# Second layer's experts on 640 places each, reached and left by indirect DMA

## Chip, cores, metric

One NeuronCore of a Trainium2 chip runs the whole program. The metric is the time of one execution on the device in microseconds.

## The reference

Two decoder layers over 16 sequences of 128 tokens, width 128. Each sub-layer is followed by a residual and a layer norm. Layer 0: a selective scan with a dense mixture of 8 experts (weights of the top two), cross attention, and routed attention. Layer 1: a selective scan, cross attention with rotary positions, and a mixture of experts with a capacity. That last part is what is changed:

```python
cap = floor(2 * 1.25 * 2048 / 8)              # 640 places per expert
logits = xt @ w_g
top_v, top_i = top_k(logits, 2)
probs = softmax(only the two chosen logits)
exp_rank = cumsum(one_hot(top_i), all first choices, then all second) - 1
exp_mask = one_hot(top_i) * (exp_rank < cap)  # later ones are dropped
exp_batches = tokens of each expert, cap rows
h = gelu(exp_batches @ c_fc); exp_out = h @ c_proj
out = sum over the token's kept choices of prob * exp_out
x = layernorm(x + out)
```

## The kernel before, in words

Activations stand as 128 features on the partitions and 512 tokens (4 sequences, one group) in the free dimension, all float32. Python unrolls a loop over the 4 groups. For each group: scan of layer 0 (`mamba(0, g)`), its norm 1, the gates, `experts(0, g)`, norm 2, attention x, norm 3, attention f (routed), norm 4, `prepare` and the scan of layer 1 (`mamba(1, g)`), norm 5, attention r, whose result goes to `res6`.

Each engine has an instruction list of its own, written out by hand (`@block.tensor`, `.scalar`, `.vector`, `.gpsimd`, `.sync`); semaphores order them. A list is worked in order, so an instruction that waits holds up those behind it.

What the steps of the prediction touch:

- **The scan loop** (`mamba`, 16 states n): VectorE scans one state (L1208), GpSimd multiplies it by its row (L331), TensorE adds the product to a sum in PSUM (`add_up`, L430), and after state 15 VectorE multiplies the sum by the gate (L1214). Rows that feed the products are copied by ScalarE into `sq` and `rs` (L930).
- **Norm 6** of a group is done one group later: TensorE subtracts the mean at the end of attention f (L691), takes the mean square behind the logits (L747), ScalarE does log and exponential, VectorE the product into `x5`, between other work (L1105). The norm of the last group stands alone behind the loop (L773, L775).
- **Work ahead**: norm, projections, convolution and step sizes of the next group's first scan are spread over the current group (`ahead_*`), in the last group too, where a fifth, unused input is loaded again.
- **Attention** (`attend`), per sequence j: TensorE makes scores (L596), VectorE their maxima (`top`, L1265), `split_tops` splits them, TensorE turns them (L605), ScalarE takes exponentials, TensorE the products (L641), VectorE divides (`over_sum`).
- **Second experts**: behind the loop the gate matmuls of all 16 tiles (L778), `top_two` on VectorE (`MAX8` L1341, index search L1345, cast L1347), ranks by two matmuls with a triangle and with ones (L787, L788) and a scan, giving a gate matrix that is zero for dropped choices. Then `experts(1, g)` for each group: for each of 8 experts, 4 slices of the hidden layer, one matmul of 512 tokens up (L536), a gelu on ScalarE (L976), one matmul down (L519); the gate of each expert is spread over the partitions by a matmul (L529), and VectorE weights and adds (L1244, L1247). Norm 7 of a group goes into the next group's experts; its store is an SP DMA.

`norm` on TensorE takes `more`, what it issues while ScalarE takes the root; without it `stay_awake(4, 4)` issues four bf16 matmuls whose result is not used.

## Time and profile before

| | us |
|---|---|
| median of 3 runs (lowest, highest) | 1871.94 (1860.98, 1873.09) |
| the profiled execution | 1874.36 |
| its span, first to last instruction | 1871.5 |
| TensorE busy | 1564.9 (84%) |
| VectorE busy | 956.7 (51%) |
| ScalarE busy | 876.1 (47%) |
| GpSimd busy | 374.7 (20%) |
| granted TensorE clock, mean | 0.951 |

In the timeline a float32 matmul has two records; rows of one kind in sequence are merged with their count, and the second number is the time in which at least one of them was busy. The bracket gives the engine's idle time before the row and what released it.

### The profile page before, as it was taken

The numbers are of one execution on the slowest core, as the hardware profiler recorded it, in microseconds if no ns is written. First come the engines' busy times: TensorE is split into PE (matmuls) and PEld (weight loads), VectorE is DVE, ScalarE is ACT, GpSimd is POOL, SyncE is SP. The second block draws the span as 40 slices with busy tenths as digits, with TensorE's granted clock in tenths as the row PEclk, the third lists the DMA queues.
The fourth block names the chain that finished last, engine by engine and source line by source line (L and its number), as shares of the span: only waits on it lengthen the run. The fifth ranks groups of instructions, "written<-read, shape, count | busy, mean of one in ns | idle before, by whom it ended". The sixth has DMA issues, their size and how long they took to land.

```text
span 1871.5 us, 21397 instructions
## 1 busy us (share of the span) xinstructions
PE 1564.9 (84%) x8440; PEld 699.8 (37%) x8472; DVE 956.7 (51%) x1353; ACT 876.1 (47%) x1460; POOL 374.7 (20%) x166
## 2 busy tenths in 40 slices
PE   3789877797898787977987878879888788899998
PEld 1234443242344332432444423324444234444343
DVE  4843346957634349567343486674324774321222
ACT  4534436545444356454343464544343744344444
POOL 0810001806300007245000054170000360000000
PEclk8999898999998998999989989999899899899999
DMA  4000000000000000000000000000200000000000
GB/s 178 6 0 1 1 1 0 1 4 6 1 1 2 1 1 0 4 6 1 0 1 1 1 1 4 7 0 1 91 1 1 0 1 1 0 0 6 6 0 11
DMA packets 3085, 16.38 MB, mean 9 GB/s; under 512 B 464, under 2 KB 976, under 8 KB 2256
## 3 DMA queue, kind: packets, MB, share of 16 engines
q1 hardware_dynamic: 2704, 10.90, 1.6%
q0 software_dynamic: 288, 4.19, 0.6%
q8 instruction: 64, 1.05, 0.2%
q14 instruction: 29, 0.24, 0.0%
HBM read 14.05 MB, written 1.05 MB: 8 GB/s over the span
## 4 chain that ended last, share of the span: by engine, by line
PE 61%; DVE 18%; ACT 8%; POOL 7%; issue 5%; DMA 0%; another core or an unknown queue 0%; DVEq 0%; POOLq 0%; ACTq 0%; SPq 0%
PE ps L536 12%; PE ps L519 12%; PE ps L618 6%; DVE arena L1208 6%; POOL arena L331 6%; PE ps L430 4%; PE ps L641 4%; PE ps L596 4%; PE ps L622 3%; DVE mx L1265 2%; DVE ps L1203 2%; ACT arena L1011 1%; POOL driven L319 1%; PE ps L357 1%; PE ps L651 1%
## 5 line engine op out<-in xcount | busy, mean ns | idle before, releaser
L976 ACT ACTIVATE arena<-ps 128x512 f32<-128x512 f32 x256 | 152.6, 597 | 279.9 <-PE ps L536 279.8
L519 PE MATMUL ps<-arena,moe_out 128*128 128x512 f32 x512 | 267.9, 605 | 12.8 <-ACT arena L976 12.8
L430 PE MATMUL ps<-arena,pw 128*128 128x512 f32 x512 | 250.8, 614 | 17.4 <-POOL arena L331 17.4
L1208 DVE TENSOR_TENSOR_SCAN arena<-dA,ps 128x1024 f32<-128x1024 f32 x96 | 219.5, 2287 | 4.6 <-ACT ps L942 1.4
L319 POOL TENSOR_TENSOR driven<-shared,b_sb 128x1024 f32<-128x1024 f32 x16 | 37.7, 2354 | 863.8 <-DVE shared L1186 863.8
L1011 ACT ACTIVATE arena<-ps 128x512 f32<-128x512 f32 (+1 forms) x256 | 136.7, 593 | 147.4 <-PE ps L622 67.4
L1244 DVE TENSOR_TENSOR arena<-ps,arena 128x512 f32<-128x512 f32 x64 | 44.3, 692 | 309.7 <-ACT arena L968 269.5
L1265 DVE TENSOR_REDUCE mx<-ps 128x16 f32<-128x2048 f32 (+1 forms) x64 | 119.1, 1866 | 119.1 <-PE ps L596 118.9
L331 POOL TENSOR_TENSOR arena<-arena,sq 128x1024 f32<-128x1024 f32 x64 | 150.6, 2353 | 64.3 <-PE ps L430 40.0
L331 POOL TENSOR_TENSOR arena<-arena,rs 128x1024 f32<-128x1024 f32 x64 | 150.5, 2352 | 15.3 <-DVE arena L1208 15.3
L519 PEld LDWEIGHTS ps<-arena,moe_out 128*128 128x128 f32 x512 | 98.6, 194 | 142.6 <-issue 122.6
L618 PE MATMUL ps<-shared 32*128 32x512 f32 (+1 forms) x512 | 137.7, 708 | 11.5 <-ACT top_rows L997 8.2
L430 PEld LDWEIGHTS ps<-arena,pw 128*128 128x128 f32 x512 | 95.9, 194 | 122.9 <-issue 78.1
L536 PE MATMUL ps<-x,moe_in 128*128 (+1 forms) x256 | 135.8, 616 | 0.0
L536 PE MATMUL ps<-even_result,moe_in 128*128 128x512 f32 x256 | 135.6, 615 | 0.0
L454 PE MATMUL ps<-bcs,sel 96*128 96x512 bf16 x160 | 63.2, 408 | 71.8 <-DVE ps L1203 29.3
L442 PE MATMUL ps<-bcs,sel 96*128 96x512 bf16 x192 | 60.9, 400 | 47.9 <-DVE arena L1208 36.8
L942 ACT ACTIVATE dA<-shared,a_neg 128x508 f32<-128x508 f32 x96 | 63.8, 712 | 64.0 <-DVE arena L1208 62.0
L596 PE MATMUL ps<-shared 32*128 32x77 f32 (+1 forms) x2048 | 76.5, 289 | 19.5 <-DVE mx L1265 10.3
L942 ACT ACTIVATE dA<-rb,a_neg 128x508 f32<-128x508 f32 x96 | 63.8, 711 | 62.0 <-DVE arena L1208 62.0
L1208 DVE TENSOR_TENSOR_SCAN arena<-ps,driven 128x1024 f32<-128x1024 f32 x32 | 73.1, 2285 | 26.2 <-POOL arena L331 26.2
L641 PE MATMUL ps<-arena,vp 77*32 77x128 f32 (+1 forms) x2048 | 69.2, 276 | 19.6 <-ACT arena L1011 19.6
(322 smaller groups left out, 2128.5 us busy)
## 6 DMA issues: line engine op xcount, KB each, us to landing
pw<-params SPq DMA_DIRECT2D x1, 2169.0 KB, 13.0
moe_in<-w_in POOLq DMA_DIRECT2D x1, 2048.0 KB, 7.9
moe_out<-w_out POOLq DMA_DIRECT2D x1, 2048.0 KB, 12.1
moe_in<-w_in SPq DMA_DIRECT2D x1, 2048.0 KB, 7.8
moe_out<-w_out SPq DMA_DIRECT2D x1, 2048.0 KB, 12.1
x_in<-x_t SPq DMA_DIRECT2D x5, 256.0 KB, 3.0
out<-even_result SPq DMA_DIRECT2D x4, 256.0 KB, 2.2
sel<-selectors SPq DMA_DIRECT2D x1, 768.0 KB, 8.6
```

Of the source, the lines that this page charges most:

```text
L331: pool.tensor_tensor(hc[:, n % 2, :, :], hs[:, n % 2, :, :], c_sb[n % 2][:, :].unsqueeze(1).broadcast_to([128, HALF, TOK]), ALU.mult).then ...
L430: mm = pe.matmul(ps[:, 4 + h, :], ident, seed[:, h, :] if n < 0 else hc[:, n % 2, h, :], start=(n < 0), stop=(n == NS - 1))
L519: mm = pe.matmul(ps[:, 2 + e % 2, :], moe_out[:, e, f, :], gelu[:, i % 4, :], start=(f == 0), stop=(f == SLICES - 1))
L536: pe.matmul(ps[:, i % 2, :], moe_in[:, e, f * 128:(f + 1) * 128], src, start=True, stop=True).then_inc(S("up"), 1)
L596: mm = pe.matmul(ps[:, first + r, i * keys:(i + 1) * keys], qm[quad(r), i, j * L:(j + 1) * L], kt[quad(r), j, at:at + keys], start=(a != "r"),
L618: pe.matmul(ps[0:keys, 4 + (k + u) % 3, :], kt[quad(r), j, at:at + keys], qm[quad(r), :, j * L:(j + 1) * L], start=True, stop=False)
L641: mm = pe.matmul(ps[quad(r), 7, i * L:(i + 1) * L], vp[0:keys, n, j, 4 * r + i, :], pt[0:keys, 4 * b + r, i * L:(i + 1) * L], start=(b == ...
L942: ins = act.activation(to[:, :, 1:], seqs(steps[:, m, :])[:, :, 1:], ACT.Exp, scale=a_neg[:, l, m, n:n + 1])
L976: act.activation(gelu[:, i % 4, :], ps[:, i % 2, :], ACT.Gelu).then_inc(S("gelu"), 1)
L1011: act.activation(pt[0:keys, u, :], ps[0:keys, 4 + k % 3, :], ACT.Exp, scale=scale).then_inc(S("exp"), 1)
L1208: dve.tensor_tensor_scan(hs[:, n % 2, :, :].rearrange("p h t -> p (h t)"), decays.rearrange("p h t -> p (h t)"), drive.rearrange("p h t -> ...
L1265: dve.tensor_reduce(mx[:, p, :].rearrange("p (r i) -> p r i", r=4), ps[:, first:first + 4, 0:4 * keys].rearrange("p r (i t) -> p r i t", i=4),
```

## The change

Each group's tokens are routed during the next group (norm 6 now ends in its first scan loop): `turn_rows` (gate logits and token rows turned to tokens on the partitions), `pick`, `choose` (top two), `count` (two matmuls), `rank` (place of each choice, carried on in `seen` from group to group). GpSimd's `scatter` writes 8 times 128 rows (token, its target row, its weight; 520 bytes) to their places in a DRAM table `slots` by indirect DMA; places beyond the table are skipped. Places are given in the order of arrival: first choices from the low end of each expert's 640, second choices from its high end. Two tables in DRAM are filled with blanks at the start. Behind the last group SP loads `slots` in four pieces, and for each expert TensorE turns 5 x 128 rows, does the 4 slices up over 640 columns, and down with the hidden rows as weights, so that tokens come out on the partitions. VectorE weights them, and GpSimd writes 5 x 128 rows to the DRAM table `choices` by indirect DMA, at (choice, token). SP loads that table, and TensorE turns and adds both choices onto the centred `x5`. The output weights are centred beforehand (`centre_out`), in the last group's attention x. The gpsimd tiles `driven` and `b_sb` share memory with the `rows` to be scattered. The last group does no work ahead any more, and its loops are unrolled in Python.

The diff, cut to what the prediction speaks of:

```diff
+        lent = sb("lent", [128, 3 * TOK])
+        driven = lent[:, 0:HALF * TOK]...
+        rows = lent[:, 0:2 * SEQ * ROW].rearrange("p (k t r) -> p k t r", k=2, t=SEQ)
+        slots = nc.dram_tensor("slots", (EXPERTS * CAPACITY, ROW), F32).ap()
+        choices = nc.dram_tensor("choices", (2 * B * L, D), F32).ap()
...
-        ORDER = (1, 2, 3, 6, 4, 5)
+        ORDER = (6, 1, 2, 3, 4, 5)
 sync:
+            sp.wait_ge(S("vector_setup"), 1)
+            sp.dma_start(slots..., blank...).then_inc(S("cleared"), 16)
+            sp.dma_start(choices..., blank...).then_inc(S("cleared"), 16)
...
-            sp.wait_ge(S("x_used"), GROUPS)
-            sp.dma_start(x_in[:, :], x_t[:, 0:TOK]).then_inc(S("x_in"), 16)
...
+            sp.wait_ge(S("scattered"), GROUPS * 2 * SEQ * 16)
+            for n, (a, b) in enumerate(((0, 1), (1, 2), (2, 4), (4, 8))):
+                sp.dma_start(xs[:, a:b, :, :]..., slots[a * CAPACITY:b * CAPACITY, :]...)
+            sp.wait_ge(S("returned"), EXPERTS * CHUNKS * 16)
+            for g in range(GROUPS):
+                for k in range(2):
+                    sp.dma_start(both[g][:, k, :, :], choices[at:at + TOK, :]...)
 gpsimd:
+            def scatter(g):
+                pool.wait_ge(S("placed"), g + 1)
+                for k in range(2):
+                    for t in range(SEQ):
+                        pool.indirect_dma_start(slots, IndirectOffsetOnAxis(ap=place[:, k, t:t + 1], axis=0),
+                                                rows[:, k, t, :], None, ...).then_inc(S("scattered"), 16)
+                    if l and g:      # ahead of the second scan
+                        scatter(g - 1)
+                        pool.wait_ge(S("scattered"), g * 2 * SEQ * 16)
...
+            scatter(GROUPS - 1)
+            for e in range(EXPERTS):
+                pool.wait_ge(S("entered"), 3 * e + 3)
+                for c in range(CHUNKS):
+                    pool.wait_ge(S("weighted"), GROUPS * EXPERTS + e * 2 + (1 if c < 3 else 2))
+                    pool.indirect_dma_start(choices, IndirectOffsetOnAxis(ap=goal[:, e, c:c + 1], axis=0),
+                                            ye[e][:, c, :], None, ...).then_inc(S("returned"), 16)
 tensor, first scan loop:
+                    if l == 0 and n == NS - 1:
+                        pe.wait_ge(S("scan"), turn * NS + NS - 1)
+                        pe.matmul(ps[:, CENTRE[6], :], W("center"), res6[:, :], ...)
+                    if l == 0 and n == NS:
+                        pe.wait_ge(S("c_copied"), turn * NS + NS)
+                        pe.wait_ge(S("squared"), norms_before(6, g) + 1)
+                        pe.matmul(ps[:, MEAN[6], :], W("mean"), sq[:, :], ...)
 tensor, attention f: 
-                    pe.matmul(ps[:, CENTRE[6], :], W("center"), res6[:, :], ...)
+                    stay_awake(4, 2)
 tensor, groups:
+                norm(2, g, ..., (lambda: turn_rows(g - 1)) if g else None)
+                norm(3, g, ..., (lambda: count(g - 1)) if g else None)
-                pe.wait_ge(S("squared"), norms_before(6, g) + 1)
-                pe.matmul(ps[:, MEAN[6], :], W("mean"), sq[:, :], ...)
 tensor, behind the groups:
+            def turn_rows(g):
+                for t in range(SEQ):
+                    pe.matmul(ps[:, 3, ...], x5[:, at:at + L], W("gate1"), ...)
+                for t in range(SEQ):
+                    mm = pe.transpose(ps[:, 2, t * D:(t + 1) * D], x5[:, at:at + L], ident)
...
+            def turn_places(e):
+                pe.wait_ge(S(f"landed..."), 16)
+                if e:
+                    pe.wait_ge(S("entered"), 3 * e - 1)
+                for c in range(CHUNKS):
+                    mm = pe.transpose(ps[:, c // 3, ...], xs[:, e, c, 0:D], ident)
+            def up(e):
+                pe.wait_ge(S("entered"), 3 * e + 2)
+                for f in range(SLICES):
+                    if i >= 2:
+                        pe.wait_ge(S("gelu"), UPS + i - 1)
+                    for h in range(2):
+                        mm = pe.matmul(ps[:, 2 + i % 2 * 2 + h, 0:WIDE], moe_in[:, e, f * 128:(f + 1) * 128],
+                                       xe[e % 2][:, h * WIDE:(h + 1) * WIDE], start=True, stop=True)
+            def down(e):
+                pe.wait_ge(S("gelu"), UPS + (e + 1) * SLICES)
+                for c in range(CHUNKS):
+                    for f in range(SLICES):
+                        mm = pe.matmul(ps[:, 6 + c // 3, ...], hidden[e % 2][f][:, c * L:(c + 1) * L],
+                                       moe_out[:, e, f, :], ...)
+            turn_places(0)
+            up(0)
+            for e in range(EXPERTS):
+                if e + 1 < EXPERTS:
+                    turn_places(e + 1)
+                    up(e + 1)
+                down(e)
...
+            for g in range(GROUPS):
+                pe.wait_ge(S(f"landed{g}"), 48)
+                for t in range(SEQ):
+                    for k in range(2):
+                        mm = pe.matmul(ps[:, g, t * L:(t + 1) * L], both[g][:, k, t, :], ident, ...)
+                pe.wait_ge(S("squared"), norms_before(7, g) + 1)
+                pe.matmul(ps[:, 4 + g, :], W("mean"), sq_of[g % 2][:, :], start=True, stop=True)
 scalar:
+                act.wait_ge(S("hc"), g * 2 * NS + NS - 1)
+                square(6, g)
+                act.wait_ge(S("hc"), g * 2 * NS + NS)
+                root(6, g)
                 ahead_square(g + 2)
...
                 norm(2, g)
+                if g:
+                    copy_rows(g - 1)
 vector:
+                if l == 0:           # end of the scan loop
+                    norm(6, g, None, x5[:, g * TOK:(g + 1) * TOK], "n6")
+                def choices_of(j):   # in attention x
+                    if g and j == 0:
+                        choose(g - 1, routes)
+                    if g + 1 == GROUPS and j:
+                        dve.wait_ge(S("moe_in1"), 32)
+                        for e in ((), (0, 1, 2), (3, 4, 5), (6, 7))[j]:
+                            centre_out(e)
-                attend("f", g, c)
+                attend("f", g, c, lambda j: rank(g - 1, routes) if g and j == 0 else None)
+            def centre_out(e):
+                weights.link(dve.tensor_reduce(mean, w, AX.X, ALU.add))
+                weights.link(dve.tensor_scalar(mean, mean, -1.0 / D, None, ALU.mult))
+                dve.tensor_tensor(w, w, mean..., ALU.add)
...
+            for e in range(EXPERTS + 1):
+                if e < EXPERTS:
+                    for b, n in enumerate((3, CHUNKS - 3)):
+                        dve.wait_ge(S("places_turned"), 2 * e + b + 1)
+                        dve.tensor_copy(xe[e % 2]..., ps[:, b, 0:n * L]).then_inc(S("entered"), 1)
+                    dve.tensor_copy(goal[:, e, :], xs[:, e, :, D]).then_inc(S("entered"), 1)
+                if e:
+                    for b, n in enumerate((3, CHUNKS - 3)):
+                        dve.wait_ge(S("down"), UPS + 2 * (e - 1) + b + 1)
+                        dve.tensor_tensor(ye[e - 1]..., ps[:, 6 + b, ...], xs[... weight ...],
+                                          ALU.mult).then_inc(S("weighted"), 1)
```

## Rows read from the trace of the kernel before

**Rows 1.** The page's chain of work that ended last, by engine and by line

```profile
PE 61%; DVE 18%; ACT 8%; POOL 7%; issue 5%; DMA 0%; another core or an unknown queue 0%; DVEq 0%; POOLq 0%; ACTq 0%; SPq 0%
PE ps L536 12%; PE ps L519 12%; PE ps L618 6%; DVE arena L1208 6%; POOL arena L331 6%; PE ps L430 4%; PE ps L641 4%; PE ps L596 4%; PE ps L622 3%; DVE mx L1265 2%; DVE ps L1203 2%; ACT arena L1011 1%; POOL driven L319 1%; PE ps L357 1%; PE ps L651 1%
```

**Rows 2.** Windows: us, busy us of PE, PEld, DVE, ACT, POOL; PEclk, DMA share, GB/s

```profile
1340.00:1400.00 60.00, 50.59 (x663) 27.14 (x665) 21.95 (x35) 25.15 (x47) 0.00 (x0) 0.91 0.08 34
1588.00:1621.00 33.00, 27.02 (x76) 15.54 (x77) 11.91 (x72) 10.76 (x15) 0.00 (x0) 0.78 0.00 0
1621.00:1864.00 243.00, 228.58 (x539) 99.34 (x538) 54.27 (x82) 113.12 (x177) 0.00 (x0) 0.97 0.01 3
```

**Rows 3.** Timeline, steady expert stage: start us, busy us, engine, line, operation

```profile
1630.91 0.38 PE L529 MATMUL ps<-bcs,sel 96*128 96x512 bf16 x1
...
1638.00 0.38 PE L529 MATMUL ps<-bcs,sel 96*128 96x512 bf16 x1
```

**Rows 4.** Timeline of TensorE behind the last group: start, busy us, line, operation

```profile
1588.47 1.13 PE L773 MATMUL ps<-res,pw 128*128 128x512 f32 x2 [0.91 <-DVE res L1524]
...
1593.57 7.00 PE L778 MATMUL ps<-pw,x 128*128 128x8 f32 x32 [2.17 <-DVE x L1105]
...
1606.83 1.02 PE L519 MATMUL ps<-arena,moe_out 128*128 128x512 f32 x2
```

**Rows 5.** Timeline, small VectorE instructions: first and last of two sequences

```profile
1272.80 0.16 DVE L1341 MAX8 heads<-den 128x8 f32<-128x8 f32 x1
...
1274.10 0.17 DVE L1405 TENSOR_TENSOR r<-heads 128x4 f32<-128x4 f32 x1
...
1444.56 0.23 DVE L1451 TENSOR_TENSOR rl<-ps,pw 128x68 f32<-128x68 f32 x1 [1.23 <-PE ps L743]
...
1447.46 0.16 DVE L1477 TENSOR_TENSOR r<-r 128x4 f32<-128x4 f32 x1
```

**Rows 6.** Timeline of GpSimd: a DMA issue and its long operation

```profile
16.67 0.54 POOL L312 DMA_DIRECT2D moe_out<-w_out  x1
...
1257.85 2.35 POOL L331 TENSOR_TENSOR arena<-arena,rs 128x1024 f32<-128x1024 f32 x1 [1.10 <-DVE arena L1208]
```

**Rows 7.** The page's DMA issues: KB each, us from issue to landing

```profile
x_in<-x_t SPq DMA_DIRECT2D x5, 256.0 KB, 3.0
out<-even_result SPq DMA_DIRECT2D x4, 256.0 KB, 2.2
```

**Rows 8.** Timeline: 128-column matmuls (start of the next), a PSUM copy

```profile
1403.05 1.05 PE L570 MATMUL ps<-pw,even_result 128*128 128x128 f32 x8
1403.94 1.02 PE L737 MATMUL ps<-sq,pw 128*128 128x512 f32 x2
...
1583.91 0.56 DVE L1300 COPY shared<-ps 128x384 f32<-128x384 f32 x1 [2.95 <-PE ps L658]
```

**Rows 9.** Timeline: end of the routed attention and of the first scan loop

```profile
1440.15 1.02 PE L691 MATMUL ps<-res,pw 128*128 128x512 f32 x2
...
1260.25 1.98 PE L430 MATMUL ps<-arena,pw 128*128 128x512 f32 x4 [1.47 <-POOL arena L331]
...
1262.27 1.23 DVE L1214 TENSOR_TENSOR yacc<-ps,sz 128x1024 f32<-128x1024 f32 x1 [4.55 <-PE ps L430]
```

**Rows 10.** Timeline of VectorE in two attentions, idle before in brackets

```profile
1354.12 1.44 DVE L1265 TENSOR_REDUCE mx<-ps 128x16 f32<-128x1232 f32 x1 [4.50 <-PE ps L596]
...
1365.53 1.44 DVE L1265 TENSOR_REDUCE mx<-ps 128x16 f32<-128x1232 f32 x1 [0.51 <-PE ps L596]
...
1421.02 2.29 DVE L1265 TENSOR_REDUCE mx<-ps 128x16 f32<-128x2048 f32 x1 [4.34 <-PE ps L596]
```

**Rows 11.** Timeline of the last norm

```profile
1864.68 0.60 ACT L810 ACTIVATE sq<-ps 128x512 f32<-128x512 f32 x1 [1.69 <-PE ps L353]
...
1865.33 1.12 PE L357 MATMUL ps<-sq,pw 128*128 128x512 f32 x2 [0.26 <-ACT sq L810]
...
1868.81 0.33 SPq L303 DMA_DIRECT2D out<-even_result  x1
```

More of the change, by code:

```diff
@@ L547, in experts @@
                         mm.then_inc(S("gates_turned"), 1)
-                    if i and f == 0 and not (count and e == 1):
+                    if i and f == 0:
                         spread(e - 1)
-                    if count and i == 7:
-                        spread(0)
-                    if l == 0 and i == 8:
+                    if i == 8:
                         pe.wait_ge(S("ctx_in"), g * 16 + 16)
@@ L719, in _ @@
                 pe.wait_ge(S("moe_in0"), 32)
-                experts(0, g, xm[:, :], lambda: pe.wait_ge(S("gates0"), g + 1))
-                norm(2, g, res[:, :], lambda: pe.wait_ge(S("res2"), g + 1))
+                experts(g, xm[:, :])
+                norm(2, g, res[:, :], lambda: pe.wait_ge(S("res2"), g + 1), (lambda: turn_rows(g - 1)) if g else None)
                 pe.wait_ge(S("n2"), g + 1)
@@ new lines, in _ @@
+            pe.wait_ge(S("moe_in1"), 32)
+            pe.wait_ge(S("weights_centred"), 2 + EXPERTS)
+            turn_places(0)
[5 more added lines that the diff above has]
+                down(e)
+            for g in range(GROUPS):
+                if g == 0:
+                    pe.wait_ge(S("entered"), 3 * EXPERTS)
+                elif g == 2:
+                    pe.wait_ge(S("gelu"), UPS + EXPERTS * SLICES)
+                pe.matmul(ps[:, g, :], W("center"), x5[:, (g + 1) * TOK:(g + 2) * TOK], start=True, stop=False)
@@ new lines, in _ @@
+            for g in range(GROUPS):
+                pe.wait_ge(S(f"landed{g}"), 48)
+                for t in range(SEQ):
+                    for k in range(2):
+                        mm = pe.matmul(ps[:, g, t * L:(t + 1) * L], both[g][:, k, t, :], ident, start=False,
+                                       stop=(k == 1 and t == SEQ - 1))
+                mm.then_inc(S("centred"), 1)
+                pe.wait_ge(S("squared"), norms_before(7, g) + 1)
+                if g == 2:
+                    pe.wait_ge(S("weighted"), GROUPS * EXPERTS + 2 * EXPERTS)
+                pe.matmul(ps[:, 4 + g, :], W("mean"), sq_of[g % 2][:, :], start=True, stop=True).then_inc(S("var"), 1)
@@ new lines, in choose @@
+            def choose(g, c):
+                dve.wait_ge(S("picked"), 3 * g + 1)
+                top_two(SEQ, c, t8)
+                dve.tensor_tensor(apart[:, 0, :], v8[:, 0:SEQ, 1], v8[:, 0:SEQ, 0], ALU.subtract).then_inc(S("pick_shift"), 1)
+                iota = W("iota").unsqueeze(1).broadcast_to([128, SEQ, EXPERTS])
+                for k in range(2):
+                    dve.tensor_scalar(apart[:, 4 + k, :], f8[:, 0:SEQ, k], float(CAPACITY), float(CAPACITY if k else -1),
+                                      ALU.mult, ALU.add)
+                    ins = dve.tensor_tensor(picks[:, k, :, :], f8[:, 0:SEQ, k:k + 1].broadcast_to([128, SEQ, EXPERTS]), iota,
+                                            ALU.is_equal)
+                ins.then_inc(S("picked"), 1)
@@ L1379, in _ @@
             ahead_norm(1)
+            dve.wait_ge(S("rest_in"), 16)
+            c.link(dve.tensor_reduce(token[:, :], W("before"), AX.X, ALU.add))
+            dve.tensor_scalar(token[:, :], token[:, :], -1.0, float(L), ALU.mult, ALU.add)
             convolve(0, 0, c)
@@ L1425, in tap @@
                         centre_weights("fp")
-                experts(0, g, c, qf[:, :], between=tap)
+                experts(g, c, qf[:, :], tap)
                 norm(2, g, None, x1[:, :], "n2")
+                if g:
+                    pick(g - 1, routes)
                 dve.wait_ge(S("k_mm_x"), g * 2 + 2)
```

433 lines of the change are left out of this document (263 added, 170 removed).

## The prediction

> **What bounds the kernel now.** I read the page's chain of work first: 61% of the span is TensorE, 18% VectorE, 8% ScalarE, 7% GpSimd, and its two largest entries, L536 and L519, are the two matmuls of the experts, 12% each [rows 1]. Then the windows: everything behind the last group takes 33 us of a slow start (granted clock 0.78) and then 243 us in which TensorE is busy 229 us at 0.97 [rows 2]. So the second layer's experts are TensorE-bound. Then the timeline there: from one gate spread to the next, one expert of one group, pass 1638.00 - 1630.91 = 7.09 us [rows 3]. In them lie eight matmuls of 512 columns and one 0.22 us spread, so one 512-column f32 matmul costs (7.09 - 0.22) / 8 = 0.86 us, in two records. All 32 pairs of expert and group would be 227 us. These pairs calculate all 8 experts for every token, and 2 of 8 are used.
>
> The first matmul after the last group's result (`res6`) starts at 1588.47 [rows 4], and the span ends at 1871.5. I forecast the new length of that stretch from T = 1588.4 on, and add what changes in the four groups. All sums are made on the profiled execution: span 1871.5, reported 1874.4, 2.9 outside the span; it lies 2.4 above the median of the runs shown (1871.9).
>
> **The tail: start.** The norm of `x5` is unchanged: 1588.47 to 1593.57 [rows 4], 5.1 us. The gate matmuls were 16 (32 records in 7.00 us, 0.22 each at the low clock) [rows 4]; `turn_rows` has 4 (8 records, 1.8) and 4 transposes (0.9), with the hand-over 2.9 in all. `pick` and `choose`: `top_two` of four tiles with its cast took 1274.10 - 1272.80 = 1.3 us [rows 5], six more small instructions at 0.15 make 0.9, the copy 0.2: 2.4. `count`: four records and two hand-overs 1.4. `rank` is 30 small instructions; 21 of such kind passed from 1444.56 to 1447.46, 0.14 each [rows 5], so 4.2. ScalarE's two row copies and its exponential lie beside that. Placed at T + 16.0.
>
> **The scatter and first load.** GpSimd issues 8 indirect DMAs of 128 rows. No indirect one is in this trace. From below: a plain DMA of 2 MB held GpSimd 0.54 us; from above: its long operation, 2.35 us [rows 6]. I take 1.2, nearer the plain one, because both build about as many descriptors, doubled since each row's address is looked up. 8 x 1.2 = 9.6 us, nothing beside it. Landing: 2.2 us, as the 256 KB store; then SP's first load (333 KB) 3.3 us, a little over the 256 KB load's 3.0 [rows 7]. T + 31.1.
>
> The Trainium skill, "DMA: Bandwidth & Descriptors", section "Anatomy of one DMA — SWDGE (gpsimd) path", holds that many descriptors can be emitted before their cost shows, and that the fixed 2 us is completion. By it an indirect issue would be near the plain 0.54 us, and the sum would be 13 x 0.66 = 8.6 us lower (eight here, five at the end). The trace shows the plain price only; no issue with an address per row.
>
> **The expert stage.** Per expert TensorE does: 5 transposes, then 4 slices of 640 columns, 0.86 x 640/512 = 1.07 each, 4.3 us; then 20 matmuls (40 records) with the hidden rows as weights and 128 columns moving. Eight such records with full 128 x 128 weights took 1403.94 - 1403.05 = 0.89 us, 0.11 each [rows 8]: 4.4 us; the transposes 0.6. That is 9.3. In addition `up` cannot start before VectorE has copied both banks of turned tokens out of PSUM, which `turn_places` fills just before: a 384-column copy took 0.56 [rows 8], the 256-column one 0.4, with hand-overs 1.2 us in which TensorE has nothing else queued. 10.5 per expert, 84 us for eight. ScalarE (4 x 0.7), VectorE (under 3) and GpSimd (5 x 1.2 = 6 of 10.5) are hidden; the later loads have 10.5 us and more each. After the wait for the scatter TensorE will be at the lower of its two levels (1.2 instead of 2.4 GHz), as it was behind the waits before 1593.57 (0.22 us for a record that takes 0.11 at the high level) and no longer at 1606.83, where two 512-column records take 1.02 [rows 4, 8]. Some 12 us at the low level cost 6. T + 121.1.
>
> **The way back.** The last expert's second bank is weighted 0.6 us after `down`; its five DMAs can start as the first bank is done, 1 us before: 3 x 1.2, then 2 x 1.2, landing 2.2: 7.2 us, then the first two loads of `both`, 3.3. T + 131.6. Per group then: 16 records (1.8), and from the square's start to the mean's end 1865.33 + 1.12 - 1864.68 = 1.8 [rows 11], with hand-overs 3.75 us at the high clock; the first two groups, after an idle TensorE, at the low one 6.3. Together 20.1. The end is the log, exponential, product and store: 1871.5 - 1865.33 - 1.12 = 5.0 [rows 11]. T + 156.7 = 1745.1, where the span now ends at T + 283.1. The tail alone gives 126.4 us.
>
> **The groups.** Norm 6 leaves the routed attention: L691 (two records, 0.86 as above [rows 9]) becomes two bf16 matmuls of 0.22, 0.4 us less in front of the last `back`, which waits in TensorE's order; VectorE's product there stands beside the gate spread and I count nothing for it (0.7 if it did end a wait). In the first scan loop its two matmuls lie in TensorE's wait for GpSimd (1.47 us before the last sum [rows 9]), but log, exponential and product take 2.2 us behind GpSimd's last product (1257.85 + 2.35 = 1260.20 [rows 6]), where the last sum takes 1.98 and lets VectorE start at 1262.27 [rows 9]: 0.2 later. ScalarE's early square is now behind them; the matmul for which it waits stands beside. Net -0.2 per group, -1 in all. The last group does no work ahead for a fifth: most of that lay under other waits, -1 (from 0 to two pairs like the last sum's, 4).
>
> `choose` (2 us) stands where VectorE idled 4.50, `rank` (4.2) where it idled 4.34 [rows 10]; queued behind them are the tops that TensorE waits for. Price 0, with 0.2 each for three groups 1; if `rank` takes 6 us it is 2 more per group. GpSimd's scatter and the waits for it lie in attention, where GpSimd is idle. `centre_out` is not hidden: 1.6 us each (a quarter of the 2.29 us reduction of 2048, 0.2, and half of the 1.23 of 1024 columns, hand-overs) [rows 9, 10]. Three stand ahead of a maximum for which VectorE now waits only 0.51 us, and whose tops then hold up TensorE; 4.7 - 0.5 = 4.2 us, at two such places, 8.4 us; the last two have room. The clears are issued early in the SP queue; behind them stands the second group's input, tens of us later: 0. Set-up 0.3. Sum -1 - 1 + 1 + 8.4 + 0.3 = +7.7 us, between -4 (all hidden) and +16.
>
> Forecast: span 1745.1 + 7.7 = 1752.8, reported 1755.7; less the 2.4 to the runs' median, 1753 us.
>
> **Rivals.** (1) GpSimd becomes the bound. If an indirect issue takes 2.35 us, 40 of them take 94 us from the first weighted bank, some 21.5 us into the stage, and end at 115.5; in the forecast the last issue ends at 90 + 5 = 95. So 20.5 more, and the scatter 9.2 more: 1783. For it: the one operation form never seen. Against: the plain issue of as many descriptors is four times shorter. (2) The clock stays at 1.2 GHz through the whole stage, because TensorE stops once per expert: 74 - 6 = 68 us, 1821. Against: attention, which stops oftener, ran at 0.91 [rows 2]. (3) All cheap: issue 0.54 and `centre_out` hidden: 1753 - 8.6 - 8.4 = 1736. (4) Slower than before, by the same queue: with c us per issue the end is 1753 + 8 (c - 1.2) + 21.5 + 40 c - 95 = 1670 + 48 c, so the gain is gone from c = 4.2 us, 33 ns for each of 128 rows, and at 4.6 it is 1891. Against: 0.54 for 2 MB.
>
> **Chances.** Forecast, 1736 to 1770: 0.68; rival 1: 0.14; rival 2: 0.05; rival 3: 0.10; rival 4: 0.03. The range leaves out rivals 2, 4: 1733 to 1788. Under 1% is what a measurement here can't tell from none: faster 0.95, same 0.02, slower 0.03.
>
> **What would show it.** In the new page GpSimd's indirect issues near 1.2 us; `up` and `down` per expert 10.5 us; first expert about 31 us behind `res6`; 35 us from last `down` to the end; in the last group's first attention two waits of TensorE for tops, 4 us each. It is wrong if the expert stage waits for GpSimd or DMA, or if the groups before it grow by more than 16 us.

## The result and the profile after

The changed kernel takes 1755.01 us (median of 4 runs, 1754.61 to 1755.51), the kernel before beside it on the same chip 1868.85 us (1860.98 to 1873.09). The ratio is 0.9396, 95% interval 0.9361 to 0.9430. In a later set of runs the same two gave 0.9389 (0.9371 to 0.9407). The profiled execution has a span of 1753.4 us and was reported as 1755.2.

The page after, its first part: busy time of each engine, share of the span and number of instructions.

```profile
span 1753.4 us, 20989 instructions
## 1 busy us (share of the span) xinstructions
PE 1416.1 (81%) x8424; PEld 673.2 (38%) x8456; DVE 930.0 (53%) x1462; ACT 774.7 (44%) x1305; POOL 445.4 (25%) x238
```

The program is still one of TensorE. What changed is the stretch behind `res6`, the last group's result. These windows of the profile after answer to [rows 2]; columns: window, us, busy us of PE, PEld, DVE, ACT, POOL, granted clock, DMA share, GB/s.

```profile
1340.00:1410.00 70.00, 52.28 (x627) 27.80 (x628) 33.87 (x74) 22.19 (x42) 0.00 (x0) 0.83 0.03 13
...
1600.00:1633.00 33.00, 8.09 (x20) 4.35 (x20) 7.06 (x54) 4.49 (x7) 7.88 (x8) 0.50 0.10 28
1643.00:1721.00 78.00, 72.03 (x467) 60.21 (x466) 14.05 (x37) 21.49 (x30) 34.27 (x35) 1.00 0.06 24
1721.00:1753.00 32.00, 16.62 (x79) 11.47 (x77) 2.77 (x5) 7.66 (x12) 4.90 (x5) 0.80 0.36 109
```

From 1643 to 1721 us TensorE is busy 72.0 of 78 us at the full clock, 2.4 GHz. Ahead of that lie 33 us in which it works 8 and has the lower level, 1.2 GHz (0.50). The chain that ended last, from `res6` on (start us, us, what), shows what these are made of; each expert repeats its rows (turn, copy, `up`, `down`).

```profile
1599.67 0.76 DVE res L1788
1600.47 2.09 PE ps L862 x2
1603.24 2.09 PE ps L864 x2
...
1626.75 0.98 POOL slots L365
1628.04 2.26 DMA slots<-lent,place
1630.31 2.95 DMA shared<-slots
1633.40 0.89 PE ps L875 x3
1634.31 0.90 DVE u L1804 x2
1635.26 7.52 PE ps L887 x16
1643.14 0.90 DVE lb L1804 x2
1644.08 4.58 PE ps L887 x16
1648.66 4.46 PE ps L898 x40
...
1726.43 2.24 DMA choices<-dA,goal
1729.09 3.16 DMA shared<-choices
1732.30 3.79 PE ps L924 x16
```

One expert for all groups is a turn (L875), VectorE's copy of it (L1804), `up` (L887) and `down` (L898), and the `up` of the next starts 10.35 us behind (on the mean of six: (1706.19 - 1644.08) / 6). The stage takes 1633.40 to 1720.56, 87.2 us. The same 8 x 4 pairs of group and expert took 227 us before [rows 3]. The timeline of GpSimd in it (start us, us, engine, line, operation, idle before):

```profile
1652.77 0.98 POOL L401 DMA_INDIRECT choices<-vp,goal  x1 [23.75 <-DVE vp L1809]
1654.05 0.98 POOL L401 DMA_INDIRECT choices<-vp,goal  x1 [0.30 <-issue]
...
1657.91 0.98 POOL L401 DMA_INDIRECT choices<-vp,goal  x1 [0.30 <-issue]
1663.12 0.98 POOL L401 DMA_INDIRECT choices<-vp,goal  x1 [4.23 <-DVE vp L1809]
```

An issue with an address per row holds GpSimd 0.98 us, and 0.30 us lie to the next: 1.28 us. Five of them are 6.4 of an expert's 10.35 us, and then GpSimd waits 4.2 us.

It doesn't wait between the last two experts. No `up` stands between their `down`s any more, so the first bank of the last one is weighted only 5.3 us behind that of the one before (VectorE, 1713.48 and 1718.79), and GpSimd is still busy with the five issues of the one before:

```profile
1718.79 0.56 DVE L1809 TENSOR_TENSOR dA<-ps,shared 128x384 f32<-128x384 f32 x1 [3.10 <-PE ps L898]
1720.01 0.98 POOL L401 DMA_INDIRECT choices<-dA,goal  x1 [0.31 <-issue]
1721.29 0.98 POOL L401 DMA_INDIRECT choices<-dA,goal  x1 [0.30 <-DVE dA L1809]
1726.43 0.98 POOL L401 DMA_INDIRECT choices<-dA,goal  x1 [0.30 <-issue]
```

The bank is ready at 1719.35 and its first issue starts at 1721.29, 1.9 us later. In all of the expert stage GpSimd decides here alone.

Two other things are in the trace that no term of the prediction has in this size. In the last group's first attention, as VectorE centres the second layer's weights, TensorE (timeline) waits 4.85 us for tops, twice, where it waited 0.62 us before, and then works at the lower level: an L728 of 32 records took 1.08 us at 1358.53 and 1.94 us behind the wait.

```profile
1358.53 1.08 PE L728 MATMUL ps<-arena,vp 77*32 77x128 f32 x32
...
1369.43 0.61 PE L692 MATMUL ps<-ident,tops 128*128 128x128 bf16 x4 [4.85 <-DVE tops L1508]
1369.97 1.94 PE L728 MATMUL ps<-arena,vp 128*32 128x128 f32 x32
```

And in groups 1 to 3 the query matmul behind norm 3, where `count` now stands in place of four `stay_awake`, runs wholly or in part at the lower level (1.78, 2.00 and 2.07 us). Group 2, the first row before and the second after the change:

```profile
1015.62 1.12 PE L733 MATMUL ps<-even_result,pw 128*128 128x512 f32 x2 [1.37 <-DVE even_result L1105]
1013.07 2.00 PE L822 MATMUL ps<-even_result,pw 128*128 128x512 f32 x2 [1.84 <-DVE even_result L1275]
```

### The profile page after: what moved, and what is told of

It reads as the page before. It is cut to its first block, busy times and chain, and to the rows that moved or that the text cites. A ratio compares the mean times of both kernels' runs of the same rounds, so it can differ in the third digit from the quotient of the medians.

```text
span 1753.4 us, 20989 instructions
## 1 busy us (share of the span) xinstructions
PE 1416.1 (81%) x8424; PEld 673.2 (38%) x8456; DVE 930.0 (53%) x1462; ACT 774.7 (44%) x1305; POOL 445.4 (25%) x238
## 4 chain that ended last, share of the span: by engine, by line
PE 56%; DVE 20%; POOL 9%; ACT 8%; issue 5%; DMA 1%; another core or an unknown queue 0%; POOLq 0%; DVEq 0%; SPq 0%
POOL arena L391 7%; PE ps L614 6%; PE ps L597 6%; PE ps L705 6%; DVE arena L1378 6%; PE ps L500 5%; PE ps L728 4%; PE ps L683 4%; PE ps L709 3%; DVE mx L1494 3%; PE ps L887 2%; PE ps L898 2%; ACT arena L1159 2%; POOL lent L379 1%; DVE ps L1373 1%
## 5 line engine op out<-in xcount | busy, mean ns | idle before, releaser
L365 POOL DMA_INDIRECT slots<-lent,place x32 | 31.6, 986 | 587.9 <-DVE place L1482 579.3
L705 PE MATMUL ps<-shared 32*128 32x512 f32 (+1 forms) x512 | 132.9, 677 | 11.5 <-ACT top_rows L1143 8.2
L1117 ACT ACTIVATE arena<-ps 128x512 f32<-128x512 f32 x128 | 76.3, 597 | 137.6 <-PE ps L614 137.5
L597 PE MATMUL ps<-arena,moe_out 128*128 128x512 f32 x256 | 132.2, 598 | 0.9 <-ACT arena L1117 0.9
L379 POOL TENSOR_TENSOR lent<-shared,lent 128x1024 f32<-128x1024 f32 x16 | 37.7, 2354 | 346.6 <-DVE shared L1356 346.6
L1411 DVE TENSOR_TENSOR arena<-ps,arena 128x512 f32<-128x512 f32 x32 | 22.1, 692 | 142.4 <-ACT arena L1109 131.2
L412 PE MATMUL ps<-ident 128*128 128x512 bf16 x316 | 89.4, 414 | 0.0
L728 PE MATMUL ps<-arena,vp 77*32 77x128 f32 (+1 forms) x2048 | 72.5, 285 | 19.6 <-ACT arena L1159 19.6
L379 POOL TENSOR_TENSOR lent<-ab,lent 128x1024 f32<-128x1024 f32 x16 | 37.6, 2350 | 196.9 <-ACT lent L1065 196.9
## 6 DMA issues: line engine op xcount, KB each, us to landing
moe_out<-w_out POOLq DMA_DIRECT2D x1, 2048.0 KB, 21.5
moe_out<-w_out SPq DMA_DIRECT2D x1, 2048.0 KB, 11.7
```

The source lines that it names most:

```text
L379: pool.tensor_tensor(driven, steps, b_sb[:, :].unsqueeze(1).broadcast_to([128, HALF, TOK]), ALU.mult).then_inc(S("driven"), 1)
L597: mm = pe.matmul(ps[:, 2 + e % 2, :], moe_out[:, e, f, :], gelu[:, i % 4, :], start=(f == 0), stop=(f == SLICES - 1))
L705: pe.matmul(ps[0:keys, 4 + (k + u) % 3, :], kt[quad(r), j, at:at + keys], qm[quad(r), :, j * L:(j + 1) * L], start=True, stop=False)
L728: mm = pe.matmul(ps[quad(r), 7, i * L:(i + 1) * L], vp[0:keys, n, j, 4 * r + i, :], pt[0:keys, 4 * b + r, i * L:(i + 1) * L], start=(b == ...
```

## The experiments

Twelve kernels ran in three sets, each on one chip (e1, e2, e3, e7; then a_again, e4, e5, e8; then e6, e9, e10, e11), where the median of before was 1872.2, 1873.0 and 1865.8 us. Two lengths of each profile are compared, both read from VectorE's rows: A, from the first gated product to `res6` of the last group, and B, from that `res6` to the end. B is 153.7 to 154.9 us in all five profiles of kernels that don't change it. A has steps in it. The stretch from the gated product to the last head of attention x, in group 3, takes 147.5 us in one execution of the changed kernel and 150.8 in another. In group 0 the same stretch takes 134.2 and 134.1 us in both of these, and 131.6 in e3, e4, e5 and e7, whose edits all lie behind it. Each kernel has one profile (the changed one two), so a difference of 3 us in A is not an effect of an edit by itself.

| kernel | median us | ratio to before, 95% | A | B |
|---|---|---|---|---|
| before | 1868.85 | | 1482.6 | 283.8 |
| after | 1755.01 | 0.9396 (0.9361 to 0.9430) | 1495.9 | 153.7 |
| after again (a_again) | 1759.07 | 0.9389 (0.9371 to 0.9407) | 1499.0 | 153.9 |
| e1_behind | 1739.71 | 0.9302 (0.9254 to 0.9351) | 1482.4 | 154.2 |
| e2_awake_x | 1746.73 | 0.9344 (0.9295 to 0.9393) | 1487.1 | 154.9 |
| e3_awake_count | 1751.61 | 0.9379 (0.9328 to 0.9431) | 1491.8 | 154.5 |
| e4_awake_tail | 1747.74 | 0.9341 (0.9321 to 0.9360) | 1492.0 | 147.7 |
| e5_double_return | 1785.48 | 0.9536 (0.9520 to 0.9551) | 1495.4 | 182.0 |
| e6_norm_alone | 1870.68 | 1.0032 (1.0009 to 1.0054) | 1479.4 | 283.9 |
| e7_turn_early | 1749.95 | 0.9368 (0.9318 to 0.9418) | 1492.0 | 147.8 |
| e8_all | 1727.36 | 0.9219 (0.9203 to 0.9235) | 1480.5 | 141.5 |
| e9_512_places | 1743.26 | 0.9341 (0.9295 to 0.9386) | 1496.1 | 141.1 |
| e10_one_column | 1784.87 | 0.9567 (0.9522 to 0.9612) | 1499.4 | 181.9 |
| e11_all_but_count | 1726.85 | 0.9257 (0.9212 to 0.9302) | 1482.4 | 141.5 |

The repeat was put on record with the second set:

> The changed kernel as it is, on the same chip as the next three, as the base that they are compared with: 1755 (1753 to 1757).

It came out 2 us above the range expected. Its A is 3.1 us longer than in the first profile, and the last group's attention x alone is 3.3 us longer. So the ranges of the second set's expectations, worked out from 1755, start from a base that is 4 us too low for that set.

**The cost of centre_out: place and clock (e1, e2).** The first moves the eight behind the tops:

```diff
                     if len(blocks) == 2 and j + 1 < SEQ:
                         top(j + 1, 1)
                         split_tops(j + 1)
+                    if behind:
+                        behind(j)
```

(`behind` is the eight calls, 3, 3 and 2, taken out of `choices_of`.)

> The changed kernel with one move: in the last group's first attention the eight centre_out stand behind split_tops(j+1) and no longer ahead of it (3, 3 and 2 at the same three places), where VectorE idles 4.9 and 7.6 us. Nothing is left out. Theory: attention x of the last group lost 14.1 us, of which 2 x 4.5 is the stall of TensorE for the tops and some 5 is TensorE's low granted clock after each stall, so the move gives back both: the step from the routed result to the attention's end falls from 147.5 to 133.5 us and the time from 1755.0 to 1741 (1739 to 1743). Rival: only the stalls go, and the rest is work that centre_out adds wherever it stands: 1746 (1745 to 1748).

Attention x of the last group, from the gated product to the last head, took 133.3 us: 147.5 after, 133.4 before. The whole loss is gone, and A is that of before. The runs give 15 us against the changed kernel's first set. Centring 2 MB of weights costs nothing if it stands behind 2 us of work (maximum and tops) in VectorE's queue, and no longer ahead of it. Its timeline shows why:

```profile
1365.79 0.23 DVE L1508 TENSOR_TENSOR tops<-mx,tops 128x16 bf16<-128x16 f32 x1
1365.89 0.68 DVE L1574 TENSOR_REDUCE tmp<-moe_out 128x4 f32<-128x512 f32 x1
...
1370.12 0.69 DVE L1576 TENSOR_TENSOR moe_out<-moe_out,tmp 128x512 f32<-128x512 f32 x1
1370.72 2.28 DVE L1494 TENSOR_REDUCE mx<-ps 128x16 f32<-128x2048 f32 x1
```

The tops are out before the centring begins, and the next maximum stands right behind it without idle time, where it waited 4.89 us in the slot before.

The second leaves centre_out alone and keeps TensorE busy in the two waits:

```diff
+                        if g + 1 == GROUPS and j in (1, 2):
+                            pe.wait_ge(S("normed"), nth(a, g) + j)
+                            stay_awake(7, 20)
                         if j + 1 < SEQ:
                             turn_tops(j + 1)
```

> The changed kernel, centre_out where it is, but TensorE runs 20 short bf16 matmuls (0.22 us each) into a free bank during its two waits for the late tops. Nothing is left out. Theory of two parts: the 9 us of stall stay, the 5 us of low clock behind them go: 1755.0 becomes 1750 (1749 to 1752), the granted clock from 1340 to 1410 us rises from 0.83 to 0.95 or more. Rival: the clock has no part in the 14 us: 1755 (1754 to 1756).

The stretch took 141.8 us, 5.7 less than 147.5 (9.0 less than 150.8). So 8.4 us (141.8 - 133.4) are the two stalls, 2 x (4.85 - 0.62) = 8.5 by TensorE's waits, and 5.7 to 9.0 the clock behind them. Timeline of TensorE in e2: the same L728 now takes 1.08 us behind the wait, and the window's clock is 0.93 (0.95 or more was expected).

```profile
1361.65 3.62 PE L412 MATMUL ps<-ident 128*128 128x512 bf16 x16
1365.79 0.40 PE L692 MATMUL ps<-ident,tops 128*128 128x128 bf16 x4 [0.53 <-DVE tops L1511]
1366.12 1.08 PE L728 MATMUL ps<-arena,vp 128*32 128x128 f32 x32
```

```profile
1340.00:1410.00 70.00, 59.62 (x631) 30.16 (x630) 34.58 (x83) 26.02 (x48) 0.00 (x0) 0.93 0.00 1
```

The median, 1746.7 us, is 2.3 below the range expected. Outside the stretch this profile is shorter as well: by 1.5 us in the step behind it (7.5 in place of 9.1), and in group 0. The set had no run of the changed kernel, so the profile's stretch is the better measure.

**Does count cost 5 us? (e3, e11)**

```diff
                 if more:
                     more()
-                else:
+                if i == 3 and g:
+                    stay_awake(4, 3)
+                elif not more:
                     stay_awake(4, 4)
```

> The changed kernel with three stay_awake matmuls (bf16, 512 columns) put behind the two short matmuls of count in norm 3 of groups 1 to 3, where count had taken the place of four of them. Nothing is left out. Theory: the step from the first attention to the keys of the routed one grew from 7.5 to 9.1 to 9.3 us because the clock falls in the wait that count doesn't fill; it goes back to 7.6 and the time falls by 3 x 1.6 = 5 us to 1750 (1749 to 1751.5). Rival: the step grew since VectorE's copy of the counts stands ahead of the keys' bias and values wait for it: no gain, 1755 (1754.5 to 1756).

The row did what the theory says, the sum didn't. The step from the last head to the keys went from 9.1, 9.2 and 9.1 us back to 7.5 in all three groups, and the query matmul to the higher level:

```profile
1008.20 1.13 PE L824 MATMUL ps<-even_result,pw 128*128 128x512 f32 x2 [1.20 <-DVE even_result L1277]
```

But e7 and e4, which keep `count` as it is and happen to have the same 131.6 us in group 0, have A = 1492.0 both, against 1491.8. In e4 the step of group 2 is 7.5 us by itself, with the same wait of 1.84 us ahead of a query matmul that takes 1.13 us, and the stretch of attention x ahead of it is 135.0 in place of 133.5. In e3 the last group's second scan took 86.6 us in place of 84.8. In e6, which has no `count` there at all, attention x of group 1 is 1.5 us longer than before (135.0 against 133.5) and the step is 7.5. Attention x and step together show it best: in groups 1 and 2 they take 142.2 to 143.0 us in every kernel that keeps `count` as it is, whichever of the two holds the low stretch, and 141.0 and 140.9 before. So a low stretch that is gone at one place can be back at another. What decides where it falls isn't shown. The set of four edits was run without this one:

> The version of four edits less the one behind count. Nothing is left out. Theory now, from the marks of eight profiles: the low clock of that step returns in another step if it is removed, so stay_awake behind count is worth 0 to 1.5 us in all: 1728 (1727 to 1730) where the four together took 1727.4. Rival: it is worth the 5 us that the step alone showed: 1732 or more.

1726.85 us against e8's 1727.36, in two sets (0.9257 and 0.9219 of their own before, with intervals that overlap); by the profiles A is 1.9 us shorter with the edit. So 0 to 2 us are left of the 5. The theory falls as to the sum; the rival of e3 (VectorE's copy) falls too, since the step did shrink. The 3.4 us between e3's 1751.6 and 1755.0 are from two sets as well and prove nothing.

**The order in the expert stage (e7).** TensorE's side of the edit; VectorE's copies go two experts ahead likewise.

```diff
             turn_places(0)
             up(0)
+            turn_places(1)
             for e in range(EXPERTS):
                 if e + 1 < EXPERTS:
-                    turn_places(e + 1)
                     up(e + 1)
+                if e + 2 < EXPERTS:
+                    turn_places(e + 2)
                 down(e)
```

> The changed kernel with another order in the expert stage: the places of expert e+2 are turned behind up(e+1) and ahead of down(e), so that VectorE's copies lie beside down(e) and up no longer waits for them; VectorE copies two experts ahead. Nothing is left out. Theory: TensorE stops for the copies 1.2 us per expert, seven of which go: an expert takes 9.1 us in place of 10.35 and the time falls by 7 x 1.25 = 9 us to 1746 (1744 to 1748). Rival: another wait takes its place (ScalarE's last slice ahead of down, or GpSimd's five issues, 6.4 us per expert, or the load of places that is now wanted earlier): under 3 us gained, 1752 or more.

The mechanism holds: from the third expert on `up` follows `down` without idle time. From the second `up` to the third it takes 9.42 us (TensorE, timeline, 1648.97 - 1639.55), from there on 9.32 us per expert.

```profile
1639.55 4.57 PE L887 MATMUL ps<-lb,moe_in 128*128 128x320 f32 x16 [0.76 <-DVE lb L1806]
1643.96 0.71 PE L875 MATMUL ps<-pw,shared 128*128 128x128 f32 x5
1644.50 4.63 PE L898 MATMUL ps<-moe_out,arena 128*128 128x128 f32 x40
1648.97 4.47 PE L887 MATMUL ps<-u,moe_in 128*128 128x320 f32 x16
```

The size was too large: 6.1 us between the first `up` and the last (64.8 in place of 70.9), and not 9, since the second `up` still waits 0.76 us and since the turn itself (L875) stays. B is 5.9 us shorter. The median, 1749.95, is above the expected 1746 for that reason.

**The waits of the tail (e4).**

```diff
+            stay_awake(4, 8)
             pe.wait_ge(S("res6"), GROUPS)
...
+            stay_awake(4, 3)
             pe.wait_ge(S("squared"), LAST + 1)
...
+            pe.wait_ge(S("placed"), GROUPS)
+            stay_awake(5, 60)
             turn_places(0)
...
+            stay_awake(5, 45)
             for g in range(GROUPS):
                 pe.wait_ge(S(f"landed{g}"), 48)
```

> The changed kernel with stay_awake matmuls (bf16, 0.22 us each at the high clock) in TensorE's three long waits behind the last group: 8 ahead of the wait for res6 and 3 behind the centring, 60 between the placing and the first turned places, 45 ahead of the first rows that come back. Nothing is left out. Theory: the low granted clock behind those waits costs 2 us in norm 6 (2.09 per matmul in place of about 1.05), 3 us in the first up (7.52 in place of 4.57) and 1.8 us in the first group that comes back (3.79 in place of 1.80 to 2), together 6 to 7 us: 1755 becomes 1748.5 (1747 to 1751). Rival: those stretches wait for ScalarE, VectorE or the loads in any case, and the added matmuls run over the end of the waits: 1755 or more.

B is 6.2 us shorter than in the repeat in the same set (147.7 against 153.9), as expected. The other 5 us between the medians, 1747.7 and 1759.1, aren't the edit's as far as is known: A is 7.0 us less in this profile (the shortest of its four runs), and all of A's work stands ahead of the edit. That the median lies in the range expected is luck in that part. The timeline shows the first `up` and the first matmuls of rows that came back:

```profile
1627.92 4.58 PE L889 MATMUL ps<-u,moe_in 128*128 128x320 f32 x16 [0.76 <-DVE u L1809]
...
1723.24 1.95 PE L929 MATMUL ps<-pw,shared 128*128 128x128 f32 x16
```

They took 7.52 and 3.79 us after the change. The third filling is too long: its 45 matmuls end at 1723.41 us, 7.3 us behind the start of the last return (1716.14), where the rows were there after 5.9 us without them (1732.30 - 1726.43). TensorE goes on without idle time, so some 1.2 to 1.4 us are lost there, as the rival has it; fewer matmuls weren't tried. "TensorE: Matmul & The Clock Gate" of the Trainium skill says under "What's actually happening" that the throttled state is the default and activity releases it. By that rule, matmuls that calculate nothing are worth their place in a wait; the trace agrees, with 4.58 against 7.52 us.

**What an indirect issue costs, and when it would bound (e5, e10).** Each return is issued twice, the second time into a `spare` array in DRAM:

```diff
+                    pool.indirect_dma_start(spare, bass.IndirectOffsetOnAxis(ap=goal[:, e, c:c + 1], axis=0),
+                                            ye[e][:, c, :], None, bounds_check=2 * B * L - 1,
+                                            oob_is_err=False).then_inc(S("returned"), 16)
```

> The changed kernel with every return issued twice, the second time into a DRAM array that nothing reads, and the final loads waiting for both. Nothing is left out. Theory: an issue holds GpSimd 0.98 us and 0.30 us lie between two, whatever else runs; GpSimd then needs 10 x 1.28 = 12.8 us per expert where TensorE takes 10.35, so it becomes the bound from the first weighted bank on (1652.8 in the profile) and issues the last at 1652.8 + 80 x 1.284 = 1755.5, where it was 1727.4: 28 us more, 1783 (1780 to 1787). Rival 1: the price of an issue is a latency that overlaps when more are queued: under 10 us more, 1765 or less. Rival 2: the DMA queue of twice as many descriptors is what becomes late: over 1790.

B grew by 28.2 us (182.0 against 153.8, the mean of the two profiles of the changed kernel), the median to 1785.48. From its first issue at 1651.83 us GpSimd never waits again and starts the 80th at 1753.28: 79 x 1.284 = 101.4. TensorE's stage is unchanged and ends at 1719; then it waits for the rows:

```profile
1759.57 3.72 PE L928 MATMUL ps<-pw,shared 128*128 128x128 f32 x16 [36.55 <-DMA shared<-choices]
```

Then the same with `ye[e][:, c, 0:1]` as the second issue's data, one column:

> The doubled return again, but the second issue of each carries one column (4 bytes a row) in place of 128 (512 bytes). Nothing is left out. Theory: the 0.98 us of an issue is the price of 128 addresses and doesn't depend on the bytes: 28 us over the changed kernel as with full rows, 1785 (1782 to 1788), and the issue takes 0.98 us. Rival: the price goes with the bytes or with the state of the queue: the second issue takes under 0.7 us and the time is 1773 or less.

B = 181.9 us, 0.1 from e5. By groups of lines in e10 (line, engine, operation, count | busy us, mean ns):

```profile
L405 POOL DMA_INDIRECT spare<-vp,goal x30 | 29.4, 981 | 9.1 <-issue 7.9 <-DVE vp L1813 1.2
L402 POOL DMA_INDIRECT choices<-vp,goal x30 | 29.4, 981 | 32.7 <-DVE vp L1813 23.8 <-issue 8.5 <-DVE dA L1813 0.3
```

4 bytes a row (L405) and 512 bytes a row (L402) cost the same 0.98 us. So the price doesn't go with the bytes. Whether it is that of the 128 addresses or of the issue as such isn't shown: fewer rows weren't tried.

**Fewer places (e9).** `CAPACITY = 640` becomes 512, and nothing else.

> The changed kernel with 512 places per expert in place of 640 (4 chunks, ups of 2 x 256 columns). It leaves out the work of the tokens beyond 512 of an expert. Theory: the stage is bound by TensorE, so it follows the number of places but for the wait for VectorE's copies: per expert up 4.57 x 0.8 = 3.66, down 4.46 x 0.8 = 3.57, turning and copies 1.32 to 1.2, in all 8.4 in place of 10.35; 8 experts 15.4 us, the slower first up 1.5, one issue less at the end 1.3, smaller loads 0.5: 18 to 19 us less than the changed kernel, 1738 (1735 to 1741). Rival: GpSimd, DMA or ScalarE set a floor near 10 us per expert, as the loads and returns of one expert follow each other: under 5 us less, 1750 or more.

An expert takes 8.56 us in place of 10.35 (1651.97 - 1643.41, `up` to `up`):

```profile
1643.41 3.81 PE L887 MATMUL ps<-lb,moe_in 128*128 128x256 f32 x16 [0.74 <-DVE lb L1804]
1647.06 3.73 PE L898 MATMUL ps<-moe_out,arena 128*128 128x128 f32 x32
1650.63 0.60 PE L875 MATMUL ps<-pw,shared 128*128 128x128 f32 x4
1651.97 3.81 PE L887 MATMUL ps<-u,moe_in 128*128 128x256 f32 x16 [0.74 <-DVE u L1804]
```

So the stage does follow TensorE's work, and no floor of GpSimd or DMA is near (but for the last two experts, whose eight issues follow each other without a wait here too). B fell by 12.6 us, not by 18 to 19, and the median, 1743.3, is above the range expected. An expert took 0.16 us more than the 8.4 counted, and the first `up` at the lower clock gave back 0.8 us (6.72 in place of 7.52) and not 1.5. The last return was issued 14.7 us earlier, but the final groups then took 2.4 us longer (1741.2 - 1717.71 = 23.5, against 1753.4 - 1732.30 = 21.1 after): the lower clock lasted through the second group as well.

```profile
1722.18 2.07 PE L930 MATMUL ps<-sq,pw 128*128 128x512 f32 x2 [0.69 <-ACT sq L1252]
1724.05 3.34 PE L924 MATMUL ps<-pw,shared 128*128 128x128 f32 x16
```

The same two rows took 1.13 and 1.95 us after the change.

**The norm by itself (e6).** In the kernel before, norm 6 alone goes from attention f to the end of the first scan loop:

```diff
-        ORDER = (1, 2, 3, 6, 4, 5)
+        ORDER = (6, 1, 2, 3, 4, 5)
...
+                    if l == 0 and n == NS - 1:
...
+                        pe.matmul(ps[:, CENTRE[6], :], W("center"), res6[:, :], start=True,
+                                  stop=True).then_inc(S("centred"), 1)
```

> The kernel before with one part of the change alone: the norm of the preceding group leaves the routed attention for the end of the first scan loop, exactly as in the changed kernel; experts of the second layer as before. Nothing is left out. The prediction priced this at -0.2 us per group. Theory from the trace of after, where groups 0 to 2 were shorter by 2 us in all: the product of norm 6 on VectorE did stand on the path in front of the gate product, so the stretch from kt_f to the routed logits and on to the end of the scan is shorter by 0.5 to 1 us per group: 3 us less than before (1 to 5). Rival 1: the gain there came from the missing work ahead and from nothing of the norm: 0 (within 1 us by the marks of the profile). Rival 2: log, exponential and product behind the last scan are late and delay every group: 1 to 2 us slower per group, 4 to 8 in all.

The two measures disagree. By the profile A is 3.2 us shorter and B the same, with the first gated product 1.2 us later: 1.9 less, within the range of the theory (1 to 5). By the runs it is slower by 0.3% (0.1 to 0.5%), 5 us. The kernel before ranged from 1855.5 to 1874.3 us beside e6, and e6 from 1869.1 to 1874.3, and the profile of before is one of its long executions (1874.4). What makes executions of before differ by up to 19 us isn't known, so a part of a few us can't be settled beside it. The runs alone would fit rival 2 (4 to 8 us slower), but the profile shows none of its delay: from `res6` to the next group's gated product it takes 60.0, 60.3 and 60.1 us, against 60.3, 60.6 and 60.2 before. Left open; the only claim is that the move alone is within some 5 us of nothing.

**Four edits together (e8).** e1, e3, e4 and e7 in one kernel:

> The changed kernel with four edits together: centre_out behind split_tops, stay_awake behind count, stay_awake in the three waits of the tail, and the places of expert e+2 turned ahead of down(e). Nothing is left out. Theory: the gains are in different stretches and add up: 14 + 3.5 + 6.5 + 6.2 = 30 us, 1725 (1722 to 1729). Rival: a TensorE that rests less is granted a lower clock in the expert stage or the scans, or the loads of places come late for the earlier turns: 1735 or more.

1727.36 us, 0.9219 of before (0.9203 to 0.9235), 31.7 us under the changed kernel in the same set. A is 18.5 below the repeat, B 12.4 below, which is e4's 6.2 and e7's 6.1. Three of the four nearly suffice (e11, within 2 us).

## Why the prediction was right

The forecast was 1753 us and the median is 1755.0. Its terms, from `res6` on, by the prediction's own steps:

- Norm 6, `turn_rows`, `pick` to `rank`: 16.0, measured 17.8 (1618.2 - 1600.4; e4 gives a part of it back). Norm 6 alone took 7.0 in place of 5.1: it now begins at the lower clock, two matmuls at 2.09 us. The small VectorE instructions came as counted.
- Eight scatters: 9.6, measured 9.8 to the start of the last. The 1.2 us that was chosen between 0.54 and 2.35 is 1.28. Here the choice mattered most. It was an estimate between two bounds, and e5 and e10 show that the price holds for 80 in a row and doesn't go with the bytes; the stated reason, a price per address, fits that and isn't shown. The prediction's rule from "DMA: Bandwidth & Descriptors" of the Trainium skill, that many descriptors come before their cost shows, would have made it 8.6 us less; the trace and the doubling speak against it for issues with an address per row.
- Landing and first load: 5.5, measured 5.4.
- The expert stage: 90, measured 87.2. 10.5 us per expert are 10.35. The low clock at its start cost 3 us, not 6 (7.52 against 4.57; e4 gives them back).
- Back to the first sum: 10.5, measured 11.7. The prediction let the last expert's five issues start as its first bank is done; they start 1.9 us later, behind those of the expert before. That GpSimd is hidden (6 of 10.5 us) holds for seven experts and not for the last.
- Four final groups 20.1, measured 16.4: only the first ran at the low clock, where two were charged. The end 5.0, measured 4.7.
- In all 156.7 from 1588.4 on, measured 153.0 from 1600.4 on.

The groups were the wrong part, +7.7 forecast and +12.0 measured, with errors of both signs. `centre_out` was charged 8.4 us. The stall is 8.4 (e2), as worked out, but the clock that falls in it adds 5.7 to 9.0, which the prediction had charged for the tail and forgot here. Up to the last group's first gated product the groups were 2.4 us shorter, where 1 was forecast for the norm's move; what gave it is open (e6). Behind the last group's `count` the steps were 1.1 us shorter, where 1 was forecast for the work ahead that is gone. `choose` and `rank` were as good as free, as said: in groups 1 and 2 the stretches that hold `choose` grew by 0.2 to 0.3 us, and those that hold `rank` (and norm 6 no longer) didn't grow. The 1.5 us at `count` in three groups were not in the sum; what taking them out gives back is 0 to 2 us in all (e3, e11). So the span, 1753.4 us, is within 0.6 of the 1752.8 forecast because the tail was 3.7 us shorter and the groups 4.3 us longer: two errors that cancel. The rest to the median is of the same kind: 2.4 us were taken off since the profiled execution of before was longer than the median, and that of after isn't (0.2); against that, the time outside the span is 1.8 us and not 2.9.

Of the rivals, GpSimd as the bound is refuted for this kernel but for the last expert's 1.9 us, and confirmed as a mechanism: at twice the issues it decides, and the cost is the 28 us worked out from 1.284 us. The prediction's 1670 + 48 c holds only where GpSimd decides. It meets the forecast's 1753 + 8 (c - 1.2) at c = 1.84, so it says nothing of this kernel's 1.28. With 2.57 us per return, as in e5, the sum it comes from (1753 + 8 x 0.08 + 21.5 + 40 x 2.57 - 95) gives 1783, and e5 measured 1785. The clock didn't stay low through the stage: the window has 1.00. The "all cheap" rival needed an issue near 0.54.

## What to carry to other kernels

A gather of the chosen rows pays when the dense work is TensorE's: here the 284 us behind `res6`, 227 of them pairs of expert and group, became 87 us of expert stage and 66 us of norms, routing, waits and ways. So count those waits as carefully as the matmuls. Put unrelated work behind the hand-over that another engine waits for, not ahead of it, and charge a stall of TensorE twice: its length and the lower clock behind it. An engine that is hidden in the steady stage can decide at its end, where the work between two hand-overs is gone. Before believing a step that improved, sum the whole stretch in several executions: a low-clock stretch can move and not go.

## What the runs showed of the hardware

- An indirect DMA of 128 rows holds GpSimd 0.98 us with 0.30 us to the next, whatever the bytes (4 or 512 a row), and whether five or eighty follow each other.
- A matmul of 512 f32 columns and its partner took 2.07 to 2.09 us at the lower clock and 1.13 at the higher, in one and the same program, according to what TensorE did before.
- One program has executions that differ by a step of 3.3 us in the stalled attention; it goes with the granted clock of that window, 0.83 against 0.76 in the repeat. Kernels with the same work up to there differ by 2.5 us in group 0 (131.6 or 134.1 us), which is unexplained.
